# 4-bit layers and shared bank: VectorE's and ScalarE's order changed, later uses of the bank

### What is the reference?

```python
x = x + attn_a(ln(x), ...)     # 16 heads of 8, causal softmax
x = x + ffn0(ln(x), ...)       # sqrt(real^2 + imag^2), two 128 x 128 projections
x = x + attn_b(ln(x), ...)     # as the first, rotated inputs, not causal
x = x + ffn0(ln(x), ...)
x = x + linear_attention(ln(x), ...)   # with its own gelu MLP
x = x + fp4_ffn(ln(x), ...)
x = x + softmax_over_queries(ln(x), ...)
x = x + fp4_ffn(ln(x), ...)

def fp4_quant_dequant(x):
    xb = x.reshape(shape[:-1] + (shape[-1] // 16, 16))
    scale = jnp.maximum(jnp.max(jnp.abs(xb), -1, keepdims=True) / 6.0, 1e-12)
    idx = jnp.searchsorted(_MID, jnp.abs(xb / scale))
    return (_GRID[idx] * jnp.sign(xb / scale) * scale).reshape(shape)

def fp4_ffn(x, w_gate, w_up, w_down):      # 128 -> 352 -> 128
    q = fp4_quant_dequant
    gate, y = q(x) @ q(w_gate).T, q(x) @ q(w_up).T
    return q(silu(gate) * y) @ q(w_down).T
```

### Which lines change?

On VectorE in a 4-bit step: the first statistics of the item being measured move in front of the block maxima and the second behind them; the residual addition moves from behind the maxima to behind the `value` products. On ScalarE: the first of the two silu moves in front of the norm. In the stream: from the second item on the k projection is asked for at 1.68 quads instead of 1.32 (its splits follow it), and v at 3.68 instead of 3.12; the two halves of the small FFN come at 1.84 and 3.10 instead of 1.34 and 1.64, with what follows them, but for the last item. The FFN's normalised rows get a buffer of their own, and the square roots of the FFN come in groups of five instead of four.

```diff
-ROOTS = 4
+ROOTS = 5
...
-        at(t0 + 1.32, "k", n)
+        k_at = 1.68 if n else 1.32
+        at(t0 + k_at, "k", n)
...
-        for a in range(2):
+        for a, first in enumerate((1.06, k_at)):
             for i in range(4):
-                at(t0 + 1.17 + 0.44 * a + 0.11 * i, "split", n, a, i)
+                at(t0 + first + (0.11 if n or a == 0 else 0.29) + 0.11 * i, "split", n, a, i)
         at(t0 + 2.20, "half", n, 0, 0)
-        at(t0 + 3.12, "v", n)
+        at(t0 + (3.68 if n else 3.12), "v", n)
...
-        at(r + 1.34, "mpart", n, 0, 0)
-        at(r + 1.64, "mpart", n, 0, 1)
-        at(r + 1.95, "mtotal", n)
+        parts = (1.84, 3.10) if n < 2 * seqs - 1 else (1.34, 1.64)
+        for half in range(2):
+            at(r + parts[half], "mpart", n, 0, half)
+        at(r + parts[1] + 0.31, "mtotal", n)
...
-    m_xn = spare[:, 0:4]
+    m_xn = sb("m_xn", [P, 4, P])
...
# fp4, scalar
+        def take_gate(s, par, t):
+            n, p = s - GATES + base, (par - GATES) % 2
+            act.wait_ge(gates_ready, per * n + t + 1)
+
+            wait(act, h_done, per * (n - 1))
+            act.activation(silu[p][:, t, :], ps[:, GATE_UP + 2 * t, 0:INNER], ACT.Silu).then_inc(silu_ready, 1)
...
+            if on(GATES):
+                take_gate(s, par, 0)
             if on(NORM):
...
             if on(GATES):
-                n, p = s - GATES + base, (par - GATES) % 2
-                for t in range(per):
-                    act.wait_ge(gates_ready, per * n + t + 1)
-
-                    wait(act, h_done, per * (n - 1))
-                    act.activation(silu[p][:, t, :], ps[:, GATE_UP + 2 * t, 0:INNER], ACT.Silu)\
-                        .then_inc(silu_ready, 1)
+                take_gate(s, par, 1)
...
# fp4, vector
+            if on(MEASURE):
+                wait(v, meanvar_ready, s + base)
+                v.bn_stats(stats[:, 0, :], xs[:, 0, :]).then_inc(stats_ready, 1)
...
                 v.tensor_reduce(amax[:, blocks], in_blocks(xh[:, some]), AX.X, ALU.max, apply_absolute_value=True)\
                     .then_inc(amax_ready, 1)
-            if on(ADD):
-                n = s - ADD + base
-                old = tiles(X, s - ADD, per)
-                v.wait_ge(out_ready, per * (n + 1))
-                v.tensor_tensor(flat(old), flat(old), ps[:, OUT, 0:WX], ALU.add).then_inc(added, 1)
+            if on(MEASURE):
+                v.bn_stats(stats[:, 1, :], xs[:, 1, :]).then_inc(stats_ready, 1)
             if quantises:
                 v.wait_ge(amax_ready, quants(s))

                 wait(v, rounded_ready, quants(s) - 2)
                 block_scales(v, amax[:, blocks], scale_up[:, blocks], scale[par][:, blocks]).then_inc(scales_ready, 1)
-            if on(MEASURE):
-                wait(v, meanvar_ready, s + base)
-                v.bn_stats(stats[:, 0, :], xs[:, 0, :]).then_inc(stats_ready, 1)
             if quantises:
                 v.wait_ge(scales_ready, quants(s))
                 v.reciprocal(inverse[:, blocks], scale_up[:, blocks]).then_inc(inverse_ready, 1)
-            if on(MEASURE):
-                v.bn_stats(stats[:, 1, :], xs[:, 1, :]).then_inc(stats_ready, 1)
             if quantises:
                 v.wait_ge(inverse_ready, quants(s))
             for cols, ready, _, _ in halves:
...
                 v.tensor_tensor(in_blocks(value[:, cols]), in_blocks(xh[:, cols]), over(inverse[:, b], 2, BLOCK),
                                 ALU.mult).then_inc(ready, 1)
+            if on(ADD):
+                n = s - ADD + base
+                old = tiles(X, s - ADD, per)
+                v.wait_ge(out_ready, per * (n + 1))
+                v.tensor_tensor(flat(old), flat(old), ps[:, OUT, 0:WX], ALU.add).then_inc(added, 1)
```

More of the change, by code:

```diff
@@ L179, in stream_order @@
         at(r + 1.10, "mT", n)
-        at(r + 1.34, "mpart", n, 0, 0)
-        at(r + 1.64, "mpart", n, 0, 1)
-        at(r + 1.95, "mtotal", n)
+        parts = (1.84, 3.10) if n < 2 * seqs - 1 else (1.34, 1.64)
+        for half in range(2):
+            at(r + parts[half], "mpart", n, 0, half)
+        at(r + parts[1] + 0.31, "mtotal", n)
         lo, hi = root_group(n, 2 * seqs)
         if n == hi:
-            at(r + 2.25, "mroot", n)
+            at(r + parts[1] + 0.61, "mroot", n)
             for i in range(hi - lo + 1):
-                at(r + 2.65 + 0.4 * i, "madd", lo + i)
+                at(r + parts[1] + 1.01 + 0.4 * i, "madd", lo + i)
     for i in range(late_loads):
@@ L247, in attention_stream @@
     spare = core["X1"]
-    m_xn = spare[:, 0:4]
-    m_xT = spare[:, 4:8].rearrange("p a c -> p (a c)")
-    m_squares = [spare[:, 8 + 4 * i:12 + 4 * i].rearrange("p a c -> p (a c)").rearrange("p (t c) -> p t c", t=2)
+    m_xn = sb("m_xn", [P, 4, P])
+    m_xT = spare[:, 0:4].rearrange("p a c -> p (a c)")
+    m_squares = [spare[:, 4 + 4 * i:8 + 4 * i].rearrange("p a c -> p (a c)").rearrange("p (t c) -> p t c", t=2)
                  for i in range(2)]
-    m_total = [spare[:, 16 + 4 * i:20 + 4 * i] for i in range(ROOTS)]
+    m_total = [spare[:, 12 + 4 * i:16 + 4 * i] for i in range(ROOTS)]
     angle, turns = [spare[:, 28 + 2 * i:30 + 2 * i].rearrange("p a c -> p (a c)") for i in range(2)]
@@ L535, in lengths @@
             act.wait_ge(m_total_ready, hi + 1)
-            some = spare[:, 16 + 4 * (lo % ROOTS):20 + 4 * (hi % ROOTS)]
+            some = spare[:, 12 + 4 * (lo % ROOTS):16 + 4 * (hi % ROOTS)]
             act.activation(some, some, ACT.Sqrt).then_inc(m_length_ready, hi - lo + 1)
```

### Where does the old version spend its time?

One profiled execution on the slowest core, in us unless ns is written; L12 is line 12 of the kernel. 1 busy time (PEld: TensorE's weight loads), 2 busy tenths in 40 slices (PEclk: granted clock), 3 DMA queues, 4 the chain that ended last, 5 costly groups with the idle time before them and its releaser, 6 DMA issues. The chain is left out here.

```text
span 1898.8 us, 37763 instructions
## 1 busy us (share of the span) xinstructions
PE 1666.7 (88%) x13213; PEld 973.0 (51%) x13293; DVE 1382.5 (73%) x4060; ACT 1049.3 (55%) x2133; POOL 431.2 (23%) x387
## 2 busy tenths in 40 slices
PE   3899989999999999997699999999998967789666
PEld 1345545543333333332367767766776655557454
DVE  7777777788778887783277667756767478866897
ACT  1566666666767667767444444444443445444553
POOL 6233323432333313301100000000000423210232
PEclk9899999999999999999799999999999988889898
DMA  5344332222322123200000000000000000000000
GB/s 97 66 62 107 68 73 45 56 53 43 51 51 35 31 39 51 51 2 1 0 2 2 2 1 2 2 3 2 2 2 2 1 1 1 1 1 1 6 18 23
DMA packets 56705, 50.00 MB, mean 26 GB/s; under 512 B 9220, under 2 KB 54468, under 8 KB 56516
## 3 DMA queue, kind: packets, MB, share of 16 engines
q1 hardware_dynamic: 53692, 46.45, 12.9%
q10 hardware_dynamic: 2824, 1.11, 0.4%
HBM read 7.10 MB, written 2.10 MB: 5 GB/s over the span
## 5 line engine op out<-in xcount | busy, mean ns | idle before, releaser
L504 ACT ACTIVATE at_probs<-ps 128x512 f32<-128x512 f32 (+1 forms) x864 | 461.7, 580 | 217.2 <-PE ps L623 120.9
L767 DVE TENSOR_REDUCE at_M<-ps 128x1 f32<-128x512 f32 x512 | 330.7, 684 | 80.4 <-PE ps L595 79.3
L595 PE MATMUL ps<-at_KS,at_QS 96*128 96x512 bf16 (+3 forms) x1024 | 323.2, 347 | 27.8 <-DMA at_KS<-at_splitk 18.9
L620 PE MATMUL ps<-at_QS,at_KS 128*128 128x512 bf16 x944 | 301.5, 340 | 10.7 <-ACT at_probs L504 10.5
L762 DVE CUSTOM_DVE_ANT_0 at_masked<-ps,at_mask_row 128x384 bf16<-128x384 f32 (+3 forms) x512 | 228.6, 487 | 67.1 <-PE ps L595 66.2
L640 PE MATMUL ps<-at_probs,at_V 128*9 128x512 f32 (+3 forms) x2048 | 229.4, 520 | 6.8 <-ACT at_probs L504 4.7
L595 PEld LDWEIGHTS ps<-at_KS,at_QS 96*128 96x128 bf16 x1024 | 93.3, 98 | 244.8 <-DVE at_M L767 102.7
L620 PEld LDWEIGHTS ps<-at_QS,at_KS 128*128 128x128 bf16 x1024 | 100.0, 98 | 83.7 <-ACT at_probs L504 26.7
L1287 DVE SCALAR_TENSOR_TENSOR la_phiq<-ps,la_ezq 128x512 f32<-128x512 f32 x64 | 44.2, 690 | 113.3 <-ACT la_ezq L1138 113.3
L849 POOL TENSOR_TENSOR la_rstd<-la_vare,mhalf 128x4 f32<-128x4 f32 x16 | 16.1, 1008 | 417.9 <-DVE la_vare L844 417.9
L623 PE MATMUL ps<-mask_kq,ident 128*128 128x128 bf16 x512 | 98.7, 220 | 10.5 <-issue 4.6
(11 more groups left out here) (262 smaller groups left out, 3417.3 us busy)
## 6 DMA issues: line engine op xcount, KB each, us to landing
at_QS<-at_splitq SPq DMA_DIRECT2D x288, 64.0 KB
at_KS<-at_splitk SPq DMA_DIRECT2D x279, 64.0 KB
out<-X SPq DMA_DIRECT2D x8, 256.0 KB, 2.3
at_QS<-at_nmT ACTq DMA_DIRECT2D x64, 8.0 KB
at_KS<-at_splitk ACTq DMA_DIRECT2D x9, 64.0 KB
w_raw<-fp_weights SPq DMA_DIRECT2D x1, 560.0 KB, 6.2
w_wv<-L_attn_a_wv SPq DMA_DIRECT2D x1, 512.0 KB, 7.4
w_wo<-L_attn_a_wo SPq DMA_DIRECT2D x1, 512.0 KB, 6.1
```

Of the source, the lines that this page charges most:

```text
L504: act.activation(v(probs[u % 8][:]), v(src), ACT.Exp, scale=layers[layer(n)]["scale"])\
L595: last = pe.matmul(ps[:, FIRST + U % 3, o * stride:o * stride + width], QS[n % 2][0:SHIFT_AT, h, qt * P:(qt + 1) * P], KS[n % 2][0:SHIFT_A ...
L620: last = pe.matmul(ps[:, SECOND + u % 3, c:c + width], KS[n % 2][:, h, kt * P:(kt + 1) * P], QS[n % 2][:, h, 512 - width:512], start=True, ...
L767: v.tensor_reduce(M[gq % 2][:, heads[0]:heads[-1] + 1, qt], src, AX.X, ALU.max).then_inc(max_free, 1)
```

### How fast was the old version?

| | |
|---|---|
| median of 3 runs | 1898.92 us |
| profiled execution, its own time | 1900.47 us |
| its span in the profile | 1898.8 us |
| TensorE busy | 1666.7 us (88%) |
| VectorE busy | 1382.5 us (73%) |
| ScalarE busy | 1049.3 us (55%) |
| GpSimd busy | 431.2 us (23%) |
| one step of the last layer, block maxima to block maxima (1799.50 to 1807.72) | 8.22 us |
| the next one (1807.72 to 1815.38) | 7.66 us |
| 1750 to 1898 us: TensorE, VectorE, ScalarE busy | 101.0, 120.6, 71.4 us of 148 |
| 430 to 1000 us: TensorE, VectorE, ScalarE busy | 513.4, 408.1, 379.5 us of 570 |

### What was expected?

VectorE was taken to set the 4-bit step, with a second chain through ScalarE's copies holding it at 7.39 us. 1898.9 - 7.5 (4-bit layers) - 4 (attention) = 1887.4 us; predicted 1887 us, range 1876 to 1896.

### Did it help?

New time over old: 0.9849, so faster.

The changed kernel takes 1872.26 us, the median of 4 runs (1870.12 to 1873.06); the kernel before, run beside it, 1900.86 us (1897.89 to 1902.96). The ratio is 0.9849, with a 95% interval of 0.983 to 0.9867: faster by about 28.6 us, where 11.5 us were forecast.

The account below looks back on a forecast made before the run.

Parts of the forecast that it names:

- both mechanisms: 4-bit layers: fewer idle times in the step, 7.5 us over 32 full steps; attention: spreading uses of the shared bank, 4 us.
- 4 us for the attention: Attention stream: spreading the shared bank's uses may return 4 of TensorE's 6.0 us of waits at the k projection.
- VectorE's own bound: 4-bit step by VectorE alone: 5.56 us from level to grid and 7.23 us for the step, against 7.65 us before.
- small dependent operations: VectorE, 4-bit step: without fillers, scale to reciprocal and reciprocal to value gain only 0.1 us together, maxima to scales 0.16.
- second chain: 4-bit step: level, `rounded` on GpSimd, transposes, ScalarE's five copies, then `power`; does not shorten, holds the step at 7.39 us.
- 32 full steps: 4-bit layers: the count of steps over which 0.24 us each was to give 7.5 us.
- slow steps: 4-bit steps of 8.22 us, second transposes 1.48 us, power wait 0.87 us behind the copies; only the silu's 0.19 us goes.
- silu's part: 4-bit step: VectorE's idle time for the silu, 0.20 us of 7.66 us, goes with the silu ahead of the norm.
- slower case: Attention: later k splits on GpSimd and later v delay stacks 0.5 us for each of 15 sequences; 1903 us, slower 0.06.

### Why was the prediction wrong?

The forecast was 1887 us, within 1876 to 1896; measured were 1872.26 us. The direction was right and both mechanisms exist, but the gain was more than twice the one forecast.

**The main cause of the outcome is the second use of the shared PSUM bank by the small FFN.** In the kernel before it was queued directly behind the tail of a quad of heads and waited there for VectorE's product, 1.08 us in six of the 7 items seen between 430 and 830 us and 0.82 in the seventh. The score matmuls behind it in TensorE's order waited too, and in one such item VectorE stood idle for 1.44 us and ScalarE for 1.61. With both FFN uses put back to their old places, and all else of the change kept, the kernel took 1891.03 us instead of 1872.26; with only the first of them put back, 1870.89 us. Not all of these 20.1 us are gain over the kernel before: moving the second use took 9.8 us off the non-causal stretch (461.0 to 451.2 us), and the 8.1 us in the causal part (409.7 to 401.6 us) are a loss that arises only when k and v move without it. With k and v in their old places the causal part ended at 405.5 us with the FFN's uses moved or not.

**The stream's gain in three steps.** From its first to its last row maximum the non-causal attention took 465.3 us before. With only the FFN's own buffer and the square roots in groups of five it took 459.3 us, with the FFN's uses moved as well 447.7, with k and v moved too 447.0. The 4-bit layers, which lie behind the stream, differ between these kernels too. So 6.0 us come from the buffer and the groups, 11.6 from the FFN's uses and 0.7 from k and v.

**The term that was mis-sized: 4 us for the attention.** The prediction read one wait of TensorE, 6.0 us at the k projection behind the copy of the maxima, and took two thirds of it. Up to the last non-causal row maximum the change gave 19.7 us (869.5 to 849.8 us). That one wait was the wrong one in two ways. 4.9 of its 6.0 us were a single event, ScalarE's turn to the square root and back, and with k moved such a turn still stopped TensorE for 3.0 us at another matmul; and with k and v alone put back to their old places the kernel took 1874.0 us, 1.7 us more. The wait that counted stood in the same answer of the trace, 7.3 us at the FFN's matmul, above the row that was quoted. It too would have been too small a number, as the second use alone gave 9.8 us in the stretch. TensorE's whole idle time there is the better measure: 26.9 us with both FFN uses back, 16.9 with only the first back, 13.7 with none back. Why it falls by more than the wait rows of the FFN was not isolated.

**The term put at nothing: fewer turns to the square root.** The prediction gives the groups of five no price. They left one turn of ScalarE in the non-causal stretch instead of two, and an item with a turn (from one v projection to the next) took 5.1 to 6.0 us longer than its neighbours, which accounts for the 6.0 us. In the time of the whole kernel they did not show when they were made alone: 1898.2 against 1901.07 us, ratio 0.9973 to 1.0011. The part behind the stretch took 2.3 us longer there, 2.1 of them busy time of TensorE for the same matmuls at a granted clock of 0.79 instead of 0.83; what lowered that clock was not tested.

**4-bit layers: VectorE's own bound was right.** The prediction put the step at 7.23 us by VectorE alone; quick steps came out at 7.17 to 7.20 us, with no idle time left ahead of the grid or the product. That the small dependent operations would lose the work between them was right in size too: scale to reciprocal is 0.24 us from start to start (0.30 before, with statistics of 0.2 us between them), reciprocal to value 0.56 us (0.58 before).

**4-bit layers: the second chain was wrong.** The prediction held that ScalarE's copies, which end 4.89 us after the level pass, would keep the step at 7.39 us. The 4.89 us stayed, but in the quick steps the copies had not been what the power waited for: it began 0.07 us behind the last of them and 0.90 us behind the value products of VectorE, and with VectorE's old order alone put back it did so again. So bringing the value products forward, from 4.06 to 3.84 us after the level pass, brought the power forward, until it met the copies at 4.77 us. The sum itself was too long as well. It added whole durations (the terms that it names make 4.89 + 0.79 + 1.2 + 0.44 = 7.32 us; it does not say what the last 0.07 us are), while by starts it is 4.77 to the power, 0.83 to the grid, 1.16 to the product and 0.44 to the level pass, 7.20 us. A quick step gains 0.45 to 0.47 us, not 0.26; the two 4-bit layers with the block between them gain 11.4 us, not 7.5. The count of 32 full steps was a little high (28 level passes have all 960 columns), and 32 times 0.24 us is 7.7, not 7.5.

**The slow steps.** Where TensorE's transposes ran slowly only the silu's part would go, 0.19 us of 8.22. That was right in kind: the slow steps of the last layer took 7.95 to 8.03 us, and 8.22 again with the silu put back, with the wait for the power still there (in the third step of the layer 1.04 us before and 1.07 after). So the silu's part was 0.19 to 0.27 us.

**The silu was worth more than its wait.** The prediction gave the silu 0.20 us of a step of 7.65. With VectorE's old order restored and the silu still ahead of the norm, quick steps took 7.37 us, so the silu's place alone gives 0.28 us; with the silu put back behind the norm, 7.45 us, so VectorE's order alone gives 0.20. The two add up to the 0.47 of both. The wait in brackets was 0.20 us with either order of VectorE; without it the product begins ahead of the end of the grid, with VectorE's old order 1.14 us behind the grid's start instead of 1.42. In the kernel's time the silu put back cost 6.2 us (1878.51), VectorE's order put back 0.8 us (1873.03), although the 4-bit stretch shows 3.8 us for the latter; run to run the time moves by as much.

**The slower case** (later k and v delay the next sequence's stacks) did not come about with the whole change. With k and v moved and the FFN uses in their old places, the causal part did end at 409.7 us instead of 404.2, where TensorE waited 7.9 us at the transpose of the maxima and 4.1 us at v, two waits that the kernel before does not show there. Whether GpSimd's later splits had a part in it was not isolated. In the causal layer the whole change gave nothing per item: from one v projection to the next it is 45.13 us against 45.06.

### What carries over to other kernels?

Where one PSUM bank serves many small uses in a fixed order, look for the uses whose reader needs several steps (here a reciprocal and a product on VectorE) and leave the next use so far behind that the bank is free when TensorE arrives at it. Read all wait rows of a shared resource before choosing the one to price, and compare the longest wait of a row with its total: 6.0 us in 6 times, the longest 4.9, is one event and not a habit. Where a kernel repeats itself, the distance from one item to the next prices a change better than a wait row. On chains within one engine add up starts, and expect a removed wait to give back a little more than its idle time, as the next instruction then begins ahead of the end of the one before (0.28 us for 0.20 here).

### What did the runs show of the hardware?

A change of ScalarE's table cost ScalarE 1.28 us and nothing visible beyond it: the load began at 607.14 us and the exponential at 608.43. The Trainium skill, "ScalarE activation tables: per-element evaluation and per-set limits", What a function is on this engine, puts one load at 1283 ns, and this trace agrees; "ScalarE: Activation LUTs", What ACT_TABLE_LOAD costs, adds a drain of about 1380 ns to every switch, which these rows do not show. A turn to the square root and back cost 1.28 + 2.34 + 1.28 = 4.90 us of ScalarE, and TensorE's wait behind it was 3.2 us. The stream lost more than that wait: in the kernel before, an item with a turn (with a square root of 1.91 us) took 62.92 or 63.74 us where the usual one took 57.79.

Behind such a turn TensorE's granted clock was below its upper level for a time. In the kernel before, TensorE was busy for 15.7 of the 20 us from 460 to 480 us, in which a turn fell, and the mean granted clock from 480 to 500 us was 0.84; around the second turn, with 15.7 us busy from 700 to 720, it was 0.96 and then 0.95.
